# The order of the prologue's jobs, and the transposes of the two output stages, in an eight-core two-layer transformer kernel

## The edit

The prologue's list is new: all latents of quarter 0, then of quarter 1, then the projections of quarters 0 and 1, the latents of quarter 2, the latents of quarter 3 among the projections of quarter 2, and the projections of quarter 3. The statistics of a tile have a place of their own in VectorE's list, at most five entries ahead of its transposes for tiles 8 to 15. Input tiles 4 to 7 wait for no weight. `w_dkv`, `w_kr` and the later weights are issued further down GpSimd's list. Half of the value copies of quarters 0 and 1, and a quarter of those of quarter 2, go from ScalarE to VectorE. In both output stages the transposes of a tile stand one group later in TensorE's list and their copy on ScalarE one tile later, ScalarE normalises the result ahead of the rows for the transposes, and the two memsets stand at the start.

```diff
--- before.py
+++ after.py
@@ -341,12 +341,12 @@
             if b:
                 m = e.matmul(out, k.ones_b[0:65, :], k.oR[:, n2 * 512:(n2 + 1) * 512], start=False, stop=True)
             m.then_inc(k.s["t_o"], 1)
-        if i - 2 in NEXT_AT:
-            if i == 4:
+        if i - 3 in NEXT_AT:
+            if i == 5:
                 e.wait_ge(rows, 32)
                 if b:
                     e.wait_ge(k.s["v_cp"], 32)
-            post_transpose(e, k, b, NEXT_AT[i - 2])
+            post_transpose(e, k, b, NEXT_AT[i - 3])
         if i == 15 and b == 0:
             e.wait_ge(k.s["a_b"], 1)
             e.wait_ge(k.s["a_tp"], 7)
@@ -410,6 +410,9 @@
 
 def post_vector(e, k, b):
     f = k.ffn[b]
+    if b == 0:
+        e.memset(k.row0[:], 0.0).then_inc(k.s["v_b"], 1)
+        e.memset(k.B2R[:], 0.0).then_inc(k.s["v_b"], 1)
     for i in range(NT):
         post_statistics(e, k, b, i)
         if i:
@@ -418,10 +421,8 @@
             post_next(e, k, b, NEXT_AT[i])
         if b == 0 and i - 1 in NEXT_AT:
             post_quantise(e, k, NEXT_AT[i - 1])
-        if b == 0 and i == 8:
+        if b == 0 and i == 4:
             v = k.s["v_b"]
-            e.memset(k.row0[:], 0.0).then_inc(v, 1)
-            e.memset(k.B2R[:], 0.0).then_inc(v, 1)
             e.wait_ge(k.s["b_ld"], 32)
             e.tensor_scalar(k.b1i[:], k.b1r[:], 64.0, None, ALU.mult).then_inc(v, 1)
             e.tensor_scalar(k.b2i[:], k.b2r[:], 64.0, None, ALU.mult).then_inc(v, 1)
@@ -471,12 +472,14 @@
 
 def post_scalar(e, k, b):
     f = k.ffn[b]
-    for i in range(NT):
+    for i in range(NT + 1):
+        if i - 4 in NEXT_AT:
+            post_turned(e, k, b, NEXT_AT[i - 4])
+        if i == NT:
+            break
+        post_normalise(e, k, b, i)
         if i - 2 in NEXT_AT:
             post_rows(e, k, b, NEXT_AT[i - 2])
-        if i - 3 in NEXT_AT:
-            post_turned(e, k, b, NEXT_AT[i - 3])
-        post_normalise(e, k, b, i)
         if b == 0 and i == 12:
             e.wait_ge(k.s["v_b"], 3)
             e.activation(k.b1f[:], k.b1i[:], AF.Identity, scale=0.25).then_inc(k.s["a_b"], 1)
@@ -597,35 +600,45 @@
     return items
 
 
-JOBS = (("dq", 0), ("T", 0), ("rc", 0), ("rs", 0), ("dq", 1), ("T", 1), ("q", 0), ("k", 0), ("dkv", 0), ("T", 2),
-        ("v", 0), ("v", 1), ("v", 2), ("dkv", 1), ("T", 3), ("v", 3), ("v", 4), ("v", 5), ("kr", 0), ("v", 6), ("v", 7))
+LATENT = (("dq", 0), ("dq", 1), ("dkv", 0), ("dkv", 1), ("kr", 0))
+PROJECT = (("rc", 0), ("rs", 0), ("q", 0), ("k", 0)) + tuple(("v", x) for x in range(8))
+
+
+def l0_mixed(jobs, others):
+
+    out, n = [], len(others)
+    for i, job in enumerate(jobs):
+        out.append(job)
+        out += others[i * n // len(jobs):(i + 1) * n // len(jobs)]
+    return out
 
 
 def l0_prologue():
 
-    order = [("T", 0, t) for t in range(4)]
-    order += [("dq", 0, 0), ("dq", 0, 1), ("T", 0, 4), ("dkv", 0, 0), ("T", 0, 5), ("dkv", 0, 1), ("T", 0, 6),
-              ("kr", 0, 0), ("T", 0, 7)]
-    for nq in range(1, 5):
-        for kind, x in JOBS:
-            if kind == "T":
-                if nq < 3:
-                    order.append(("T", nq, 4 * nq + 4 + x))
-            elif kind in ("dq", "dkv", "kr"):
-                if nq < 4:
-                    order.append((kind, nq, x))
-            else:
-                order.append((kind, nq - 1, x))
+    def quarter(which, nq):
+        return [(kind, nq, x) for kind, x in which]
+
+    def turns(*ts):
+        return [("T", 0, t) for t in ts]
+
+    order = turns(0, 1, 2, 3) + l0_mixed(quarter(LATENT, 0), turns(4, 5, 6, 7)) + quarter(LATENT, 1)
+    order += l0_mixed(quarter(PROJECT, 0), turns(8, 9)) + l0_mixed(quarter(PROJECT, 1), turns(10, 11))
+    order += l0_mixed(quarter(LATENT, 2), turns(12, 13, 14, 15))
+    order += l0_mixed(quarter(LATENT, 3), quarter(PROJECT, 2)) + quarter(PROJECT, 3)
     plan, jobs, counts = [], [], {"a_pre": 0, "v_pre": 0}
+    added = {"v_kr": 0, "v_qr": 0}
     for kind, nq, x in order:
         p = Kern()
         p.kind, p.nq, p.x = kind, nq, x
         if kind != "T":
             p.n = len(jobs)
-            act = kind in ("dq", "q") or (kind == "v" and (nq < 3 or x % 2 == 0))
+            act = kind in ("dq", "q") or (kind == "v" and x % (4 if nq == 2 else 2) != 1)
             p.sem = "a_pre" if act else "v_pre"
             counts[p.sem] += 1
             p.done = (p.sem, counts[p.sem])
+            p.added = [x for x in added.items() if x[1]]
+            if kind in ("kr", "rs"):
+                added["v_kr" if kind == "kr" else "v_qr"] += 1
             jobs.append(p)
         plan.append(p)
     return plan, jobs
@@ -686,9 +699,6 @@
     for t in range(NT):
         if t >= 8:
             e.wait_ge(k.s["a_lnx"], t - 7)
-        if t == 4:
-            e.wait_ge(k.s["w0_ld"], 16)
-            e.wait_ge(k.s["w0_kv"], 16)
         e.dma_start(out=k.xin[t % 8][:], in_=k.h["x"][t * 128:(t + 1) * 128, :]).then_inc(k.s[f"x{t % 8}"], 16)
         if t == 7:
             for dst, src in ((k.mask2, "mask2"), (k.cos, "cos"), (k.sin, "sin")):
@@ -744,10 +754,9 @@
     e.wait_ge(k.s["g_k"], 4)
     e.memset(k.ones64[:, 16:32], 1.0).then_inc(k.s["g_k"], 1)
     e.dma_start(out=k.w_dqb[:], in_=k.h["w_dq"]).then_inc(k.s["w0_ld"], 16)
-    e.dma_start(out=k.w_dkvb[:], in_=k.h["w_dkv"]).then_inc(k.s["w0_kv"], 16)
-    e.dma_start(out=k.w_krb[:], in_=k.h["w_kr"]).then_inc(k.s["w0_kr"], 16)
-    late = {2: (k.w_qrb, "w_qr", "w_rp"), 3: (k.w_qrsb, "w_qrs", "w_rp"), 4: (k.w_uqb, "w_uq", "w_at"),
-            5: (k.w_ukb, "w_uk", "w_at"), 6: (k.w_uvb, "w_uv", "w_av")}
+    late = {0: ((k.w_dkvb, "w_dkv", "w0_kv"), (k.w_krb, "w_kr", "w0_kr")),
+            3: ((k.w_qrb, "w_qr", "w_rp"), (k.w_qrsb, "w_qrs", "w_rp")), 4: ((k.w_uqb, "w_uq", "w_at"),),
+            5: ((k.w_ukb, "w_uk", "w_at"),), 6: ((k.w_uvb, "w_uv", "w_av"),)}
     g, vv, rstd, nmr = k.s["g_l0"], k.small["ln0_vv"], k.small["ln0_rstd"], k.small["ln0_nmr"]
     for t in range(NT):
         c = slice(t, t + 1)
@@ -758,8 +767,7 @@
         e.wait_ge(g, 2 * t + 2)
         e.tensor_scalar(nmr[:, c], k.mv0[:, 2 * t:2 * t + 1], rstd[:, c], -1.0, ALU.mult,
                         ALU.mult).then_inc(k.s["g_n0"], 1)
-        if t in late:
-            dst, src, sem = late[t]
+        for dst, src, sem in late.get(t, ()):
             e.dma_start(out=dst[:], in_=k.h[src]).then_inc(k.s[sem], 16)
 
     e.wait_ge(k.s["t_pre"], l0_job(k, "kr", 3).n + 1)
@@ -944,33 +952,35 @@
             e.tensor_copy(k.v0[:, kc * D + h * 512:kc * D + (h + 1) * 512], bank).then_inc(k.s["v_pre"], 1)
         elif p.kind == "kr":
             e.wait_ge(k.s["c2_ld"], 48)
-            if p.nq:
-                e.wait_ge(k.s["v_qr"], p.nq)
-                e.wait_ge(k.s["v_kr"], p.nq)
+            for sem, n in p.added:
+                e.wait_ge(k.s[sem], n)
             e.tensor_tensor(k.rt[0][0:32, :], bank[0:32, :], k.cos[0:32, c], ALU.mult).then_inc(k.s["v_rt"], 1)
             e.tensor_tensor(k.rt[1][0:32, :], bank[32:64, :], k.sin[32:64, c], ALU.mult).then_inc(k.s["v_pre"], 1)
             l0_wait_job(e, k, p)
             e.wait_ge(k.s["v_rt"], p.nq + 1)
             e.tensor_tensor(k.kr[0:32, c], k.rt[0][0:32, :], k.rt[1][0:32, :], ALU.add).then_inc(k.s["v_kr"], 1)
         elif p.kind == "rc":
-            if p.nq:
-                e.wait_ge(k.s["v_qr"], p.nq)
-            e.wait_ge(k.s["v_kr"], p.nq + 1)
+            for sem, n in p.added:
+                e.wait_ge(k.s[sem], n)
             e.tensor_tensor(k.rt[0][:], bank, k.cos[:, c], ALU.mult).then_inc(k.s["v_pre"], 1)
         else:
             e.tensor_tensor(k.rt[1][:], bank, k.sin[:, c], ALU.mult).then_inc(k.s["v_pre"], 1)
             l0_wait_job(e, k, p)
             e.tensor_tensor(k.qr[0][:, c], k.rt[0][:], k.rt[1][:], ALU.add).then_inc(k.s["v_qr"], 1)
 
+    behind = {}
+    for t in range(2, NT):
+        at = [i for i, p in enumerate(k.l0p) if p.kind == "T" and p.x in (t - 2, t)]
+        behind[at[0] if t < 8 else max(at[0], at[1] - 5)] = t
     statistics(0)
     statistics(1)
-    for p in k.l0p:
+    for i, p in enumerate(k.l0p):
         if p.kind == "T":
             dve_tp_evac(e, k, "ln0", k.lnT0, p.x)
-            if p.x + 2 < NT:
-                statistics(p.x + 2)
         elif p.sem == "v_pre":
             evacuate(p)
+        if i in behind:
+            statistics(behind[i])
     items, steps = k.l0, l0_steps(k)
     def unit(u):
         c, ps = slice(u.nq * 512, (u.nq + 1) * 512), k.psB[:, 1536:2048]
```

## The program it belongs to

```python
def _L0_attn_ref(x, W_DQ, W_UQ, W_QR, W_DKV, W_UK, W_UV, W_KR, W_O):
    c_q = x @ W_DQ                                   # latent of 256
    Qc = (c_q @ W_UQ)...; Qr = rope((c_q @ W_QR)...)
    c_kv = x @ W_DKV
    Kc = (c_kv @ W_UK)...; Kr = rope((x @ W_KR)[:, None, :, :])
    V = (c_kv @ W_UV)...
    ...
    return attn @ W_O

x = L0_attn_x                                        # (8, 2048, 1024)
x = x + _layernorm(_L0_attn_ref(_layernorm(x), ...))
x = x + _layernorm(_L0_ffn_ref(_layernorm(x), ...))  # int8 fixed point, 1024 -> 4096 -> 1024
x = x + _layernorm(_L1_attn_ref(_layernorm(x), ...)) # out = ctx @ out_w.T + out_b
x = x + _layernorm(_L1_ffn_ref(_layernorm(x), ...))  # ternary weights, RMS norms
return x
```

## Where the time went without the edit

| what | value |
|---|---|
| timed runs, median of 3 (lowest to highest) | 2349.59 us (2229.60 to 2358.43) |
| profiled execution, its own time | 2230.63 us |
| its span (slowest core), of all cores | 2228.8 us, 2217.5 to 2228.8 |
| TensorE matmul busy | 2048.1 us (92%) |
| ScalarE, VectorE, GpSimd busy | 1346.2, 1157.9, 463.5 us |
| mean granted TensorE clock of that core | 0.978 |
| prologue (to the last projection's copy) | 0 to 105.9 us |
| output stage of layer 0, of layer 1 | 463.1 to 548.3 us, 1643.4 to 1738.9 us |

### Its profile

The page is one execution under the profiler, slowest core; times in us unless marked ns, Lnnn a source line. Parts: engine busy times, 40 slices in busy tenths (PEclk is TensorE's granted clock), DMA queues, the critical chain, the costliest instruction groups (busy, mean ns, idle before and its releaser), DMA issues.

```text
span 2228.8 us, 53593 instructions; the slowest of 8 cores (2217.5 to 2228.8 us)
## 1 busy us (share of the span) xinstructions
PE 2048.1 (92%) x19461; PEld 877.2 (39%) x19461; DVE 1157.9 (52%) x1988; ACT 1346.2 (60%) x1423; POOL 463.5 (21%) x825
## 2 busy tenths in 40 slices
PE   4999999987999999998999999999887889999995
PEld 2433333333444444444433333333333344444442
DVE  4667777677852283015355545554346676534213
ACT  2588888854763254004499999998954573036302
POOL 2123232355311130004000000000125541130002
PEclk9999999999999999999999999999998999999998
DMA  9221121341777722220143444433220558622236
GB/s 232 54 50 45 42 49 42 99 148 55 241 215 227 197 70 64 74 68 10 28 97 89 102 101 98 105 92 87 57 64 11 182 167 263 224 77 79 76 103 219
DMA packets 158949, 240.01 MB, mean 108 GB/s; under 512 B 34564, under 2 KB 87204, under 8 KB 158568
## 3 DMA queue, kind: packets, MB, share of 16 engines
q1 hardware_dynamic: 123192, 180.87, 28.2%
q0 software_dynamic: 35504, 55.72, 10.0%
HBM read 183.97 MB, written 41.94 MB: 101 GB/s over the span
## 4 chain that ended last, share of the span: by engine, by line
PE 68%; ACT 11%; issue 8%; DVE 6%; POOL 3%; DMA 2%; ACTq 0%; DVEq 0%; SPq 0%; POOLq 0%
PE psA L1282 11%; PE psA L1324 9%; PE psB L1324 9%; ACT pbuf L2168 6%; PE psB L1888 6%; PE psB L1282 5%; PE psA L1937 5%; PE psA L849 5%; PE psB L1950 3%; ACT pbuf L1075 3%; PE psB L886 3%; PE psA L338 2%; PE psB L1962 2%; PE psA L1871 1%; PE psB L1360 1%
## 5 line engine op out<-in xcount | busy, mean ns | idle before, releaser
L2168 ACT ACTIVATE pbuf<-psA,negb 128x1024 bf16<-128x1024 f32 x512 | 526.6, 1135 | 12.0 <-PE psA L1937 8.6
L1282 PE MATMUL psA<-xT,wb 128*128 128x512 bf16 x1408 | 316.2, 382 | 12.2 <-ACT hbuf L1580 6.3
L1075 ACT ACTIVATE pbuf<-psA,nb 128x1024 bf16<-128x1024 f32 (+1 forms) x320 | 295.4, 988 | 48.9 <-PE psA L849 47.9
L1324 PE MATMUL psA<-wb,hbuf 128*128 128x512 bf16 x896 | 232.3, 379 | 0.5 <-DVE s_ss L1536 0.5
L1324 PE MATMUL psB<-wb,hbuf 128*128 128x512 bf16 x896 | 231.9, 379 | 0.0
L1937 PE MATMUL psA<-qpair,kpair 64*128 64x512 bf16 x1024 | 200.3, 386 | 18.6 <-ACT pbuf L2168 13.1
L1282 PEld LDWEIGHTS psA<-xT,wb 128*128 128x128 bf16 x1408 | 137.3, 98 | 178.5 <-issue 19.8
L1950 PE MATMUL psB<-pbuf,v_km 128*32 128x512 bf16 x2048 | 195.8, 383 | 0.7 <-ACT pbuf L2168 0.6
L1000 DVE TENSOR_SCALAR pbuf<-pbuf 128x1024 bf16<-128x1024 bf16 (+1 forms) x320 | 136.5, 432 | 89.1 <-ACT pbuf L1075 88.4
L1282 PE MATMUL psB<-xT,wb 128*128 128x512 bf16 x640 | 146.3, 382 | 3.8 <-ACT hbuf L1580 3.8
L1166 POOL DMA_DIRECT2D wq_scr<-wb x128 | 76.7, 599 | 298.4 <-ACT wb L1416 153.4
(11 more groups left out here) (272 smaller groups left out, 3099.7 us busy)
## 6 DMA issues: line engine op xcount, KB each, us to landing
wb<-wq_scr SPq DMA_DIRECT2D x144, 256.0 KB, 2.7
wq_scr<-wb POOLq DMA_DIRECT2D x128, 256.0 KB, 5.2
wraw<-w1t SPq DMA_DIRECT2D x32, 512.0 KB, 6.3
wraw<-w2t SPq DMA_DIRECT2D x32, 512.0 KB, 6.4
al_wf<-wupt SPq DMA_DIRECT2D x64, 256.0 KB, 3.3
al_wf<-wdnt SPq DMA_DIRECT2D x64, 256.0 KB, 3.0
wraw<-wupt SPq DMA_DIRECT2D x32, 512.0 KB, 5.2
wraw<-wdnt SPq DMA_DIRECT2D x32, 512.0 KB, 5.5
```

The costliest lines, as they stand in the source:

```text
L1075: e.activation(k.pbuf[it.e % NP0][:].rearrange("p (h c) -> p h c", c=512)[:, :, it.off:512], slot.rearrange("p (h c) -> p h c", c=512)[:, ...
L1282: mm = e.matmul(ff_pair(k, hc)[:, th * 512:(th + 1) * 512], f.wb[(p * 64 + 2 * hg + c // 4) % NW][:, (c % 4) * 256 + hx * 128:(c % 4) * 25 ...
L1324: return e.matmul(ff_bank(k, tt), f.hbuf[:, hc * 1024 + tt * 128:hc * 1024 + (tt + 1) * 128], w[:, (hc % 2) * 512:(hc % 2 + 1) * 512], sta ...
L2168: e.activation(k.pbuf1[n % NP1][:], k.psA[:, (n % 2) * 1024:(n % 2 + 1) * 1024], AF.Exp, scale=1.0, bias=k.negb[j % 2][:]).then_inc(k.s["a ...
```

## Measured

The kernel now needs 1.9% more time.

The changed kernel is slower by 1.9%: ratio to the kernel before 1.0194, 95% interval 1.0178 to 1.021. Its undisturbed runs took 2275.59, 2275.72 and 2276.24 us. In some runs of either kernel the cores of a die were granted a lower TensorE clock; those are left out of the comparison, and since the 2349.59 us given for the kernel before is one of them, that kernel is to be read as about 2230 us.

A forecast was written before the change was run, and what follows sets the result against it. It took TensorE as nearly busy in the prologue after quarter 1 starts, and VectorE and GpSimd as setting the output stages' pace. From 2230.6 us it took 10 (prologue) and 12 (both output stages): 2209 us, range 2197 to 2226.

The forecast's parts named there:

- 10 us won in the prologue: Prologue: 8.4 us from quarter 1 starting earlier, perhaps 3 more before transposes, less VectorE's added value copies; taken as 10 us.
- 6 us net in each output stage: Output stages: 12 us of waits covered in each, less 5 to 6 us given back; about 6 us net, 12 in both.
- the prologue's end moves by as much as the second quarter's first job (quarter 1) starts earlier: Prologue: TensorE is nearly busy for 55.7 us from quarter 1's start, so its end moves equally, 8.4 us.
- the 8.4 us read from one core: Prologue: TensorE's idle time before quarter 1's first latent job, 8.44 us, expected to be won by moving tile 8's statistics.
- VectorE's added copies as the danger: Prologue: more copies on VectorE could hold up the ring, part of the strongest way to a slower kernel, 2242 us.
- one more group of matmuls ahead of each transpose covers most of the waits in the output stages: Output stages: about 3.5 us of matmuls covers most of each wait; only two thirds counted, 12 us in each stage.
- the eighth tile, turned late, gives back 5 to 6 us in each stage: Output stages' end: its copy stands behind the last normalising, so the first feed-forward matmul waits, costing 5 to 6 us each.
- The way to a slower kernel that the forecast named: VectorE's copies hold up the prologue, GpSimd's chain keeps output stages at old pace, only two late copies are felt: 2242 us.

## Afterwards

### Why the prediction was wrong

The forecast was 2209 us, 1% faster, by 10 us won in the prologue and 6 us net in each output stage. The kernel takes 2276 us, 1.9% more. The main cause is that the change put work on the helping engines so late in their own lists that TensorE, in its new list, had to wait for it. In the prologue, where two thirds of the loss lie, the statistics of tiles 8 to 15 were put at most five list entries ahead of their transposes, and the first scores (the matmuls that open the attention) start at 132.1 us in place of 103.7. With the statistics put back behind the copy of two tiles before, and all else of the new prologue kept, they start at 115.1. The other third of the loss lies in the two output stages, 7.9 and 4.9 us, where ScalarE's new order held back rows that were ready.

**The forecast said that the prologue's end moves by as much as the second quarter's first job (quarter 1) starts earlier, and that the work behind it stays.** This step failed. The start of quarter 1 did move, though by less than the 8.4 us read from one core: that wait was 8.4 us on the core profiled, but 3.0 to 8.1 us on the others, and the start went from 46.8 to 44.4 us in the median of the cores (49.9 to 45.4 on the last). But from there to the first scores it took 56.8 us before and 87.7 us after, for the same matmuls. I had counted TensorE's busy time as what must follow, and not asked whether the four-engine chain behind each transpose would keep up with a list in which short jobs stand around it. A projection of a key or query block takes 0.43 us at full clock (starts at 56.10 and 56.54 us), the chain from statistics to transposes 4.8 us (59.89 to 64.66). Before, latent jobs of 1.7 us each stood between. In the new list TensorE had only four short jobs, 1.7 us, to do after the block behind which the statistics of tile 8 stand. VectorE came to these statistics 3.6 us after that block was done, as six rotary instructions stood ahead of them. So 3.6 + 4.8 - 1.7 = 6.7 us of waiting before tile 8: the larger share comes from the chain, the other from VectorE's own arrears. TensorE waited 6.67, 2.92, 4.40 and 2.67 us before tiles 8 to 11.

**What each part of the prologue was worth.** Of 28.3 us more until the first scores, the place of the statistics accounts for 16.9. With the statistics early, moving the transposes away from the latents that need their copy took 5.9 us more, and the whole kernel could no longer be told from the one before (ratio 1.0007, interval 0.996 to 1.0054); giving the value copies back to ScalarE instead took 5.5 us. The two were not combined, and 5.5 us of the prologue's loss are left in the better of these runs. I had named VectorE's added copies as the danger. They are a cost, but at 5.5 us a smaller one than the place of the statistics.

**Waits cost more than their length.** This was missing from the sum. On one core (core 1) the prologue's TensorE time rose from 71.5 busy and 29.3 idle us before to 81.0 busy and 51.9 idle after, for the same 384 matmuls: 9.5 of 32.1 us are matmuls that ran slower, at a mean granted clock of 0.90 for 0.98. Next come the windows of the changed kernel, and then of the kernel with the statistics early and the transposes moved, over the same 26 us of this core:

```profile
65.00:91.00 26.00, 15.43 (x67) 6.90 (x64) 15.15 (x27) 9.15 (x12) 4.23 (x12) 0.76 0.06 14
```

```profile
65.00:91.00 26.00, 21.25 (x123) 9.62 (x122) 18.21 (x32) 10.42 (x14) 4.23 (x12) 1.00 0.07 16
```

The columns are busy time and count of TensorE, its weight loads, VectorE, ScalarE and GpSimd, then the granted clock, the DMA engines' busy share and GB/s. With 10.6 us idle and a mean clock of 0.76 TensorE got through 67 matmuls; with 4.8 us idle and a clock of 1.00 through 123, with five sets of eight short transposes among them against three. So the counts hold the idle time, the clock and the mix together. For the clock alone, groups of one kind are compared: in the changed kernel's first output stage 16 matmuls took 3.62 us behind no wait and 5.85 us behind a wait of 5.42 us. The Trainium skill, in "TensorE: Matmul & The Clock Gate", section "HAM oscillation — how this bites in real kernels", says that waits between bursts of matmuls let the clock fall to its low level, so that every burst starts slowly. The trace agrees: from 514.17 to 517.50 us, right behind that wait, the granted clock was 0.50, and from 521.36 to 524.98 us it was 1.00.

**The forecast said that one more group of matmuls ahead of each transpose covers most of the waits in the output stages, 12 us in each.** The mechanism was right, but the step missed the other half of the diff. ScalarE's order was turned round as well: it normalises the result of the group just finished before it makes the rows of an older tile, which lie ready. In the changed kernel rows that could be made from 507.9 us on were made at 512.99, behind a normalising that waited 4.00 us for its scale. So the rows came later about as much as the transposes did, and the waits before the transposes stayed at 18.0 and 20.9 us. With the rows first again, all else of the output stages' change kept and the prologue of before, the waits fell to 8.6 and 10.5 us, the stages to 77.7 and 88.5 us from 93.0 and 101.9, and the kernel ran at 0.9958 of the kernel before (interval 0.9939 to 0.9978). The waits fell by 9.8 and 8.4 us then, less than the 12 us forecast; the net win in the stages, 7.1 and 9.0 us, is somewhat more than the 6 us each forecast for the change as it stood. The forecast had no term for the swap.

**The forecast said that the eighth tile, turned late, gives back 5 to 6 us in each stage.** This held in the main: the first feed-forward matmul waits 7.1 and 6.5 us for the copy of that tile, where it waited 0.9 and 2.5 before, so 6.2 and 4.0 us more. As nothing was won against it, it shows in full in stages that are 7.9 and 4.9 us longer.

**The way to a slower kernel that the forecast named** gave 2242 us, by nothing won in the prologue, the late copies, and output stages at their old pace. With the changed output stages on the old prologue the lowest run took 2246.93 us, which is near. It had no term for a prologue that gets slower as a whole, and that is where two thirds of the loss lies.

The stages account for 40 of the 44 us between the cores' medians. The last few are spent behind the first matmul of the last feed-forward block, also in the runs that have the changed output stages alone (2 to 3 us, medians of cores); their cause stays open.

### What to carry to other kernels

When jobs are put in another order on the engine that bounds a kernel, convert the lead of every helping step from list entries into time: entries between, times the length of those very jobs, against the latency of the chain and what the helping engine is behind by (here 1.7 us of jobs against 4.8 us of chain and 3.6 us of arrears). On each helping engine put work whose input is already there ahead of work that waits for the newest result; one swap of two lines on ScalarE turned a gain of 16 us in two stages into a loss of 13. And price a wait of several us on TensorE above its length, since here the matmuls behind such waits ran slowly.

### What the runs showed of the hardware that was not expected

The price of a wait in matmul speed: behind a wait of 5.42 us, 16 matmuls of 128x512 took 5.85 us, their weight loads spaced 0.43 us apart, where such a group takes 3.62 us at full clock. These are the rows of the changed kernel's first output stage, behind that wait and behind none, and the windows at the same places, with the one before the wait first:

```profile
514.98 5.85 PE L338 MATMUL psA<-w_ob,attn 128*128 128x512 bf16 x16
...
521.36 3.62 PE L338 MATMUL psB<-w_ob,attn 128*128 128x512 bf16 x16
```

```profile
506.00:511.00 5.00, 2.75 (x13) 1.07 (x11) 4.66 (x8) 1.20 (x1) 3.45 (x7) 1.00 0.82 257
511.00:514.17 3.17, 0.00 (x0) 0.03 (x1) 1.16 (x4) 2.15 (x2) 0.56 (x2) 0.76 0.08 28
514.17:517.50 3.33, 3.33 (x14) 1.70 (x15) 3.23 (x6) 0.00 (x0) 1.15 (x2) 0.50 0.00 0
521.36:524.98 3.62, 3.62 (x20) 1.67 (x18) 3.41 (x7) 0.86 (x2) 2.12 (x4) 1.00 0.00 0
```

The granted clock was at its upper level (1.00, 2.4 GHz) until the wait, fell while TensorE was idle, and was at its lower level (0.50, 1.2 GHz) behind it. Shorter waits differ: behind one of 3.70 us, at 532.12 us in this stage, the eight transposes still took 0.61 us, as at full clock, and the 16 matmuls behind them 5.30 us. Behind waits of 0.33 to 0.78 us, in the prologue with the statistics early, the eight transposes took 0.61 us as well.

In the first output stage as a whole the granted clock was 0.89 in the changed kernel and 0.95 with ScalarE's rows first again.

```profile
488.00:581.00 93.00, 67.88 (x323) 30.81 (x322) 66.93 (x110) 38.02 (x38) 47.63 (x80) 0.89 0.31 89
```

```profile
458.70:534.00 75.30, 62.25 (x323) 28.79 (x321) 64.73 (x108) 34.30 (x34) 45.48 (x78) 0.95 0.31 95
```

The same 323 matmuls took 5.6 us less of TensorE's time there.
